# An attention and routed-experts kernel: the value output's transpose directly behind its product, the attention's addition one slot later, the scatters in two of four slots

## The chip, the cores and the metric

The kernel runs on one core of one Trainium2 chip. The metric is the device time of one execution in microseconds, from the launch to the last result written. A core has four computing engines that run at once, each through its own list of instructions in order: PE (TensorE, matrix products), DVE (VectorE), ACT (ScalarE) and POOL (GpSimd). SP (SyncE) starts most of the transfers, also in order. They wait for each other through semaphores only.

## What is computed

For 16 sequences of 512 tokens with 128 features, a causal attention with 16 heads of 8 features, then a layer of eight experts of which each token takes two. Cut to what matters:

```python
x = x + attention(layernorm(x))                  # 16 heads, causal softmax
#   out = softmax(q k^T / sqrt(8) + mask) v ;  out.reshape(B, -1, S)
#   result = einsum('bds,nhd->bsd', out, W_out)  # W_out is summed over n and h
h = layernorm(x)
probs = softmax(h @ Wr + br);  topw, topi = top_k(probs, 2);  topw /= topw.sum()
y_e = layernorm(h + (gelu(h @ Wi_e + bi_e) * sigmoid(h @ Wg_e + bg_e)) @ Wo_e + bo_e) * gamma_e + beta_e
x = x + sum over the two chosen experts of topw * y_e
```

## The kernel before

The program has three parts: the attention with everything up to the routing (the first 830 us), a short tail of that part, and the expert blocks (from about 878 us), which read the tokens sorted by expert. The change touches the first part only.

The attention works on groups of four heads; a batch is one sequence and has four groups, so there are 64 groups. The work around one group is laid out as a **slot**, a string of tokens in the table `SLOT`, one string for each of the four groups of a batch. `schedule()` walks through the strings and yields (kind, k, n); every engine walks through the same list `ORDER` and emits its own part of each token. So a token's place in the string sets its place in the list of each engine that has work for it, and nothing else does. What the tokens are:

- A0 to A5 (three groups ahead): PE computes scores q k^T of 128 queries (L619, the mask added by L623), DVE takes their negated row maximum (L759). There are two score buffers, so PE's A-step k waits for DVE's step k-2.
- mT, mE, mW, mR (two groups ahead): PE transposes the maxima, DVE copies them out, SP writes them to a scratch in HBM (L501) and, when that has landed, reads them back into a row of `q_stack` (L505). B0 of that group waits for it.
- B0 to B11 (one group ahead): PE computes the scores transposed (L636), ACT the exponentials (L717), POOL zeroes what the causal mask forbids (L591, `affine_select`).
- PV0 to PV3: PE multiplies the exponentials with the values (L649) into the one buffer `pv`. PV0 of a group waits until DVE has read `pv` of the group before.
- OT: DVE transposes `pv` into `o_t` (L772). RC: its reciprocal of the denominators (L777). ON: POOL scales the output (L597, L602), and SP stores it (L512).
- AR: SP loads the finished attention of a batch (L248). out: POOL adds it to `x_all` (L259). ln2, rs2, zn: statistics on DVE, the inverse deviation on POOL (L377), the normalised rows on POOL (L382). zT: PE transposes them (L396). LG, LGa, Ra to Rf, EX, CM: the router on PE, ACT and DVE; Rf writes the rows' places `dest`.
- S0 to S7: POOL scatters the batch's rows to the experts' regions with an indirect DMA each (L271).
- ln, rs1, xn, xT, Q, Ql, K, Kl, ST, V: the same for the layer norm and the projections ahead of the attention, two batches ahead. Kl is on DVE (L753); ST stores the keys and queries from SP (L446, L448); SR loads a group's keys and queries from SP (L455, L458), and that of slot 0 waits for the store of ST.

The waits that the steps below speak of:

```python
# PE, pv_part:      if kk == 0: ... pe.wait_ge(pv_read, n)
# DVE, OT:          dve.wait_ge(pv_written, n + 1)
#                   if n > 0: dve.wait_ge(on_done, n)
# POOL, out:        pool.wait_ge(att_loaded, 16 * 2 * (n + 1))
# PE, zT and xT:    pe.wait_ge(ln2_done, n + 1)   /   pe.wait_ge(ln1_done, n + 1)
```

`ln2_done` and `ln1_done` are set by POOL at the end of zn and xn.

Of the kernel before, what the change touches and what calls it, by code (L numbers as in the profile page):

```python
# [5 lines left out]
def attention_and_routed_experts(nc, x, w_qkv, w_out, wr, br, wi, bi, wg, bg, wo, bo, gamma, beta, out,  # L6
# [26 lines left out]
    with ctx:  # L33
        part = ctx

        def sb(name, shape, dt=F32):
            return part.enter_context(nc.sbuf_tensor(name, shape, dt))
# [4 lines left out]
        def sem(name):  # L42
# [85 lines left out]
        xn = sb("xn", [P, NT, D])  # L128
# [61 lines left out]


        SLOT = {
# [4 lines left out]
        }  # L197
        AHEAD = {"SR": 4, "A": 3, "mT": 2, "mE": 2, "mW": 2, "mR": 2, "B": 1, "PV": 0, "OT": 0, "RC": 0, "ON": 0}
        BATCH_OF = {"ln": 2, "rs1": 2, "xn": 2, "xT": 2, "Q": 2, "Ql": 2, "K": 2, "Kl": 2, "ST": 2, "V": 1, "XL": 0,
# [1038 lines left out]
```

## Time and profile before

| | |
|---|---|
| time, median of 3 runs | 1310.53 us (1308.95 to 1314.0) |
| the profiled execution: its time, its span | 1312.31 us, 1310.3 us |
| busy, share of the span | PE 84%, DVE 75%, POOL 60%, ACT 57% |
| granted TensorE clock, mean of the span | 0.954 of full speed |

The span runs from the first to the last instruction; 2.0 us of the execution's time lie outside it. A busy share is an average over parts of the program with different limits, so the stretches of the attention are read one by one below. Slots are numbered 0 to 3 in a batch. Where times of a slot are given, the slot begins with its PV0.

### The profile page before, as it was taken

To read this page: it belongs to the slowest core of one execution; us is meant where nothing else is said; L and a number is where in the kernel's file an instruction comes from. 1 tells how busy PE (TensorE), PEld (TensorE's weight loads), DVE (VectorE), ACT (ScalarE), POOL (GpSimd) and SP (SyncE) were. 2 spreads that over 40 slices of the span, in tenths; PEclk is the share of its full clock that TensorE was granted. 3 is DMA by queue.
4 is the path that set the end of the run, shared out by engine and by line. 5 is a ranking of instruction groups with operands and counts; after the bars stand their busy time and mean duration, and the time that the engine had idled before them with its cause. 6 is when DMAs were issued, how large, how long until landed. Compare 5 with 4: busy or idle time off the path is not lost. (4 is left out here: it accounts for less than half of the span.)

```text
span 1310.3 us, 27443 instructions
## 1 busy us (share of the span) xinstructions
PE 1104.3 (84%) x8654; PEld 830.9 (63%) x8654; DVE 987.5 (75%) x2802; ACT 740.5 (57%) x1663; POOL 787.8 (60%) x1453
## 2 busy tenths in 40 slices
PE   1699988988998988998989998329999999999920
PEld 0465555655665655655655654129999999999920
DVE  4566777777777777777777775357888888888849
ACT  0155545555555545555555555238888888888810
POOL 1146665765775765775775776554666666666630
PEclk9999999999999999999999999659999999999965
DMA  2334345334334334334324331341111111111138
GB/s 64 100 111 125 130 131 151 123 103 123 115 92 137 109 83 133 112 83 137 109 83 138 115 84 34 92 123 34 51 56 52 50 53 56 50 50 56 32 98 306
DMA packets 144413, 127.37 MB, mean 97 GB/s; under 512 B 71848, under 2 KB 104624, under 8 KB 144272
## 3 DMA queue, kind: packets, MB, share of 16 engines
q1 hardware_dynamic: 133328, 103.59, 27.2%
q0 software_dynamic: 8640, 17.84, 4.1%
q10 hardware_dynamic: 2304, 4.20, 0.8%
q8 instruction: 72, 1.18, 0.4%
q14 instruction: 69, 0.57, 0.1%
HBM read 71.13 MB, written 54.43 MB: 96 GB/s over the span
## 5 line engine op out<-in xcount | busy, mean ns | idle before, releaser
L717 ACT ACTIVATE probs<-st 128x384 f32<-128x384 f32 (+1 forms) x768 | 379.3, 525 | 317.1 <-PE st L636 314.9
L759 DVE TENSOR_REDUCE neg_max<-sa 128x2 fp32r<-128x1024 f32 (+3 forms) x384 | 390.9, 1030 | 184.2 <-PE sa L623 184.0
L591 POOL TENSOR_SCALAR_AFFINE_SELECT probs<-probs 128x128 f32<-128x128 f32 (+1 forms) x768 | 243.3, 332 | 165.6 <-ACT probs L717 158.1
L636 PE MATMUL st<-q_stack,k_pad 128*128 128x256 f32 (+2 forms) x1024 | 324.6, 391 | 15.8 <-DMA q_stack<-max_scratch 8.8
L619 PE MATMUL sa<-k_pad,q_stack 128*128 128x256 f32 (+2 forms) x1024 | 244.2, 341 | 14.0 <-DVE neg_max L759 8.3
L636 PEld LDWEIGHTS st<-q_stack,k_pad 128*128 128x128 f32 x1024 | 170.5, 191 | 117.4 <-ACT probs L717 64.7
L649 PE MATMUL pv<-probs,v_aug 128*32 128x512 f32 (+3 forms) x2048 | 168.6, 448 | 33.0 <-DVE o_t L772 26.1
L997 POOL DMA_INDIRECT y_scratch<-z,to_row x142 | 170.6, 1202 | 35.9 <-issue 35.9
L619 PEld LDWEIGHTS sa<-k_pad,q_stack 128*128 128x128 f32 x1024 | 157.9, 192 | 37.1 <-DVE neg_max L759 16.3
L1031 PE MATMUL up<-xt_hi,w_cur 128*128 128x256 f32 x568 | 167.8, 295 | 0.0
L1032 PE MATMUL up<-xt_lo,w_cur 128*128 128x256 f32 x568 | 161.7, 285 | 0.0
L1033 PE MATMUL up<-xt_hi,w_cur 128*128 128x256 f32 x568 | 161.4, 284 | 0.0
L1045 PE MATMUL y_ps<-wo_sb,hid 128*128 x1136 | 150.1, 282 | 0.0
L271 POOL DMA_INDIRECT rows_scratch<-xn,dest x128 | 129.1, 1008 | 24.4 <-issue 23.2
L991 POOL TENSOR_TENSOR inv_dev<-inv_dev,minus_half 128x2 f32<-128x2 f32 x71 | 75.8, 1067 | 106.2 <-DVE inv_dev L1151 106.1
L1045 PEld LDWEIGHTS y_ps<-wo_sb,hid 128*128 128x128 f32 x1136 | 138.8, 193 | 0.8
L1115 DVE SCALAR_TENSOR_TENSOR hid<-gate,gelu 128x512 f32<-128x512 f32 x142 | 97.8, 689 | 44.9 <-ACT gate L1085 44.9
L623 PE MATMUL sa<-maskneg,identb 128*128 128x128 bf16 (+1 forms) x768 | 124.7, 245 | 0.0
L1085 ACT ACTIVATE gate<-up,b_cur 128x256 f32<-128x256 f32 x284 | 122.3, 501 | 0.0
L1082 ACT ACTIVATE gelu<-up,b_cur 128x256 f32<-128x256 f32 x284 | 120.0, 485 | 1.6 <-PE up L1033 1.5
L649 PEld LDWEIGHTS pv<-probs,v_aug 128*32 128x32 f32 x2048 | 56.0, 111 | 100.8 <-POOL probs L591 51.8
L1031 PEld LDWEIGHTS up<-xt_hi,w_cur 128*128 128x128 f32 x568 | 109.8, 193 | 1.2 <-ACT w_cur L1068 0.4
(158 smaller groups left out, 1528.6 us busy)
## 6 DMA issues: line engine op xcount, KB each, us to landing
q_stack<-q_scratch SPq DMA_DIRECT2D x64, 256.0 KB, 2.6
k_pad<-k_scratch SPq DMA_DIRECT2D x256, 64.0 KB, 2.4
xg<-rows_scratch SPq DMA_DIRECT2D x71, 130.0 KB, 2.1
q_scratch<-q_hi SPq DMA_DIRECT2D x16, 512.0 KB, 3.1
k_scratch<-k_hi SPq DMA_DIRECT2D x16, 512.0 KB, 3.0
y<-y_scratch SPq DMA_DIRECT2D x16, 512.0 KB, 5.8
q_scratch<-q_lo SPq DMA_DIRECT2D x17, 256.0 KB, 3.2
k_scratch<-k_lo SPq DMA_DIRECT2D x17, 256.0 KB, 3.8
```

Of the source, the lines that this page charges most:

```text
L271: pool.indirect_dma_start(rows_d, bass.IndirectOffsetOnAxis(dest[:, n % 2, k:k + 1], 0), xn2[:, n % 2, k % NT, :], None).then_inc(rows_sto ...
L591: pool.affine_select(out=blk, in_=blk, compare_op=ALU.is_ge, fill=0.0, base=0, pattern=[[0, w], [1, P]], channel_multiplier=-1).then_inc(m ...
L619: nc.tensor.matmul(sa[:, s % 2, h // each, at:at + width], q_stack[:, g, i * P:(i + 1) * P], k_pad[:, G * g + j, 0:width], start=True, sto ...
L636: last = nc.tensor.matmul(st[:, t % 2, at:at + w], k_pad[:, G * g + j, kk * P:(kk + 1) * P], q_stack[:, g, S - w:S], start=True, stop=True)
L649: last = nc.tensor.matmul(pv[R * j:R * j + R, kk * P:S], v_aug[:, b % 2, kk, G * g + j, :], probs[:, n % 2, j, PT_OFF[kk]:PT_OFF[kk] + w], ...
L717: nc.scalar.activation(probs[:, n % 2, j, lo:lo + w], st[:, k % 2, at:at + w], ACT.Exp).then_inc(exp_done, 1)
L759: V.tensor_reduce(neg_max[:, n % 2, heads[0]:heads[-1] + 1, i], scores[:, :, 0:(i + 1) * P], AX.X, ALU.max, negate=True).then_inc(sa_read, 1)
L997: pool.indirect_dma_start(y2_d, bass.IndirectOffsetOnAxis(to_row[:, u, h:h + 1], 0), z[:, u % NR, h, :], None).then_inc(scattered[u % NR], 16)
L1031: nc.tensor.matmul(dst, lo, xt_hi[:, b2, :], start=True, stop=False)
L1032: nc.tensor.matmul(dst, hi, xt_lo[:, b2, :], start=False, stop=False)
L1033: last = nc.tensor.matmul(dst, hi, xt_hi[:, b2, :], start=False, stop=True)
L1045: last = nc.tensor.matmul(y_ps[h][:, :], hid[:, u % 2, c, h * P:(h + 1) * P], wo_sb[:, bass.ds(e * (FC * D) + c * D, D)], start=False, sto ...
```

## The change

Only the four strings of `SLOT` change. OT moves from behind B11 to directly behind PV3; RC from behind B11 to behind A5. out moves from slot 0 (behind B8) to slot 1 (behind PV0). The eight scatters of a batch, three in slot 1, three in slot 2 and two in slot 3, become four in slot 1 and four in slot 2. zn and xn go behind ON instead of ahead of it. Nothing is added or left out.

```diff
-            0: "... B8 out CM Re B9 PV1 PV2 PV3 mR B10 A5 Rf B11 OT RC ON",
-            1: "SR A0 B0 B1 PV0 S0 B2 A1 B3 mT mE A2 B4 mW S1 B5 A3 B6 B7 A4 ln2 B8 S2 B9 PV1 PV2 PV3 mR rs2 B10 A5 B11 OT RC zn ON",
-            2: "SR A0 B0 B1 PV0 S3 B2 A1 B3 mT mE A2 zT B4 mW S4 B5 A3 ln B6 B7 A4 LG B8 S5 B9 PV1 PV2 PV3 mR rs1 B10 A5 LGa B11 OT RC xn ON",
-            3: "SR A0 Ra B0 B1 PV0 S6 B2 ... EX xT B4 mW S7 B5 ... B9 PV1 PV2 PV3 K mR B10 A5 Kl ST B11 OT RC ON",
+            0: "... B8 CM Re B9 PV1 PV2 PV3 OT mR B10 A5 RC Rf B11 ON",
+            1: "SR A0 B0 B1 PV0 out S0 B2 A1 B3 mT mE A2 S1 B4 mW B5 A3 S2 B6 B7 A4 ln2 B8 S3 B9 PV1 PV2 PV3 OT mR rs2 B10 A5 RC B11 ON zn",
+            2: "SR A0 B0 B1 PV0 S4 B2 A1 B3 mT mE A2 S5 zT B4 mW B5 A3 ln S6 B6 B7 A4 LG B8 S7 B9 PV1 PV2 PV3 OT mR rs1 B10 A5 RC LGa B11 ON xn",
+            3: "SR A0 Ra B0 B1 PV0 B2 ... EX xT B4 mW B5 ... B9 PV1 PV2 PV3 OT K mR B10 A5 RC Kl ST B11 ON",
```

What stands in the lists, at three places. The lists of PE and of SP are the same before and after. First DVE's list in a slot 0 (`-` before, `+` after; `neg_max ... 128x4` is the maximum of A5, `slot` to `dest` is Rf):

```order
 L360 TENSOR_SCALAR xn<-id 128x4
-L759 TENSOR_REDUCE neg_max<-sa 128x4
+L772 STREAM_TRANSPOSE o_t<-pv 128x512
+L759 TENSOR_REDUCE neg_max<-sa 128x4
+L777 RECIPROCAL r_den<-o_t 128x16
 L364 TENSOR_TENSOR slot<-misc,slot 128x40
 L367 TENSOR_TENSOR tmp<-oh,slot 128x64
 L369 TENSOR_REDUCE dest_f<-tmp 128x8
 L373 CAST dest<-dest_f 128x8
-L772 STREAM_TRANSPOSE o_t<-pv 128x512
-L777 RECIPROCAL r_den<-o_t 128x16
 L759 TENSOR_REDUCE neg_max<-sa 128x2 x2
```

The transpose stood behind A5's maximum and the four operations of Rf; now it stands ahead of all of them, and the reciprocal between the two.

Second, POOL's list in a slot 1 with scatters, before, from the masks of B0 and B1 to the scaling of ON (L382 is zn):

```order
L591 AFFINE_SELECT probs<-probs 128x128 x2
L271 DMA rows_scratch<-xn,dest 69376x130
L591 AFFINE_SELECT probs<-probs 128x128 x3
L271 DMA rows_scratch<-xn,dest 69376x130
L591 AFFINE_SELECT probs<-probs 128x128 x3
L591 AFFINE_SELECT probs<-probs 128x256
L271 DMA rows_scratch<-xn,dest 69376x130
L591 AFFINE_SELECT probs<-probs 128x256
L377 TENSOR_TENSOR rstd<-rstd,minus_half 128x4
L591 AFFINE_SELECT probs<-probs 128x256 x2
L382 TENSOR_SCALAR xn<-x_all,nmean,rstd 128x128 x4
L597 TENSOR_TENSOR r_scale<-r_den,wsum 128x16
```

And the same slot after, its first part:

```order
L591 AFFINE_SELECT probs<-probs 128x128 x2
L259 TENSOR_TENSOR x_all<-x_all,att 128x512
L271 DMA rows_scratch<-xn,dest 69376x130
L591 AFFINE_SELECT probs<-probs 128x128 x2
L271 DMA rows_scratch<-xn,dest 69376x130
L591 AFFINE_SELECT probs<-probs 128x128 x2
L271 DMA rows_scratch<-xn,dest 69376x130
L591 AFFINE_SELECT probs<-probs 128x128 x2
L591 AFFINE_SELECT probs<-probs 128x256
L271 DMA rows_scratch<-xn,dest 69376x130
L591 AFFINE_SELECT probs<-probs 128x256
L377 TENSOR_TENSOR rstd<-rstd,minus_half 128x4
```

and its end:

```order
L377 TENSOR_TENSOR rstd<-rstd,minus_half 128x4
L591 AFFINE_SELECT probs<-probs 128x256 x2
L597 TENSOR_TENSOR r_scale<-r_den,wsum 128x16
L602 TENSOR_TENSOR o_n<-o_t,r_scale 128x128
L382 TENSOR_SCALAR xn<-x_all,nmean,rstd 128x128 x4
```

So zn now has the addition, a fourth scatter and both operations of ON ahead of it. Slot 2 changes alike, with no addition and with xn in the place of zn; slots 0 and 3 have masks and ON only.

## Rows read from the trace of the kernel before

**Rows 1.** Busy time by stretch: one slot 1, then ten whole batches.

```profile
core 0: us, PE busy (x) PEld busy (x) DVE busy (x) ACT busy (x) POOL busy (x), PEclk, DMA share, GB/s
518.87:528.84 9.97, 9.83 (x77) 6.20 (x78) 8.58 (x20) 5.07 (x11) 8.31 (x18) 1.00 0.32 83
...
261.50:746.54 485.04, 444.03 (x3411) 284.30 (x3411) 371.93 (x841) 263.04 (x541) 326.44 (x750) 1.00 0.37 110
```

**Rows 2.** Waits: total us, times, longest. Three of 300 to 800 us.

```profile
PE pv L649 <- DVE o_t L772: 18.0, 19, 1.7
...
PE pv L649 <- POOL probs L591: 4.1, 9, 1.7
...
POOL x_all L259 <- DMA att<-att_scratch: 31.0, 10, 3.9
```

**Rows 3.** Waits as in Rows 2, one of the whole span.

```profile
PE st L636 <- DMA q_stack<-max_scratch: 8.8, 12, 1.7
```

**Rows 4.** PE in time, one batch: start, length, instruction, [idle before <- releaser].

```profile
504.33 1.07 PE L649 MATMUL pv<-probs,v_aug 128*32 128x512 f32 x8 [0.74 <-DVE o_t L772]
...
516.46 0.73 PE L636 MATMUL st<-q_stack,k_pad 128*128 128x512 f32 x2 [0.34 <-DMA q_stack<-max_scratch]
518.87 1.07 PE L649 MATMUL pv<-probs,v_aug 128*32 128x512 f32 x8 [1.68 <-DVE o_t L772]
...
527.99 0.72 PE L636 MATMUL st<-q_stack,k_pad 128*128 128x512 f32 x2
528.84 1.07 PE L649 MATMUL pv<-probs,v_aug 128*32 128x512 f32 x8
...
531.64 0.61 PE L396 MATMUL misc<-ident,xn 128*128 128x128 f32 x4
...
543.18 0.61 PE L396 MATMUL misc<-ident,xn 128*128 128x128 f32 x4
```

**Rows 5.** DVE in time, the same batch: A5 and OT of slot 0.

```profile
515.32 0.69 DVE L759 TENSOR_REDUCE neg_max<-sa 128x4 fp32r<-128x512 f32 x1 [1.67 <-PE sa L623]
...
518.02 0.70 DVE L772 STREAM_TRANSPOSE o_t<-pv 128x512 f32<-128x512 f32 x1
```

**Rows 6.** One line of Rf, ten batches: ns min/median/max.

```profile
L367 DVE TENSOR_TENSOR tmp<-oh,slot x10: 224/281/1335, 322.0 to 758.4; 128x64 f32<-128x64 f32 x10
```

**Rows 7.** ACT, the same batch: the exponentials of B0 and B1, slot 1's group.

```profile
517.05 1.08 ACT L717 ACTIVATE probs<-st 128x512 f32<-128x512 f32 x2 [1.01 <-PE st L636]
```

**Rows 8.** POOL in time, the same batch: end of slot 0, slot 1.

```profile
516.09 1.27 POOL L259 TENSOR_TENSOR x_all<-x_all,att 128x512 f32<-128x512 f32 x1 [3.73 <-DMA att<-att_scratch]
...
519.39 0.52 POOL L602 TENSOR_TENSOR o_n<-o_t,r_scale 128x128 f32<-128x128 f32 x1
519.86 0.54 POOL L591 TENSOR_SCALAR_AFFINE_SELECT probs<-probs 128x128 f32<-128x128 f32 x2
520.57 1.01 POOL L271 DMA_INDIRECT rows_scratch<-xn,dest  x1 [0.16 <-issue]
...
527.22 1.04 POOL L377 TENSOR_TENSOR rstd<-rstd,minus_half 128x4 f32<-128x4 f32 x1
528.24 0.75 POOL L591 TENSOR_SCALAR_AFFINE_SELECT probs<-probs 128x256 f32<-128x256 f32 x2
529.00 1.73 POOL L382 TENSOR_SCALAR xn<-x_all,nmean,rstd 128x128 f32<-128x128 f32 x4
530.71 0.21 POOL L597 TENSOR_TENSOR r_scale<-r_den,wsum 128x16 f32<-128x16 f32 x1
```

**Rows 9.** SP in time: mR of slot 0, of two batches.

```profile
514.02 0.52 SPq L505 DMA_DIRECT2D q_stack<-max_scratch  x1
...
754.51 0.52 SPq L505 DMA_DIRECT2D q_stack<-max_scratch  x1
```

**Rows 10.** PE in time: B0 behind the second, one late B0, the last batch.

```profile
758.13 0.72 PE L636 MATMUL st<-q_stack,k_pad 128*128 128x512 f32 x2
...
236.47 0.74 PE L636 MATMUL st<-q_stack,k_pad 128*128 128x512 f32 x2 [0.95 <-DMA q_stack<-max_scratch]
...
804.92 0.50 PE L636 MATMUL st<-q_stack,k_pad 128*128 128x512 f32 x1 [0.35 <-ACT probs L717]
...
817.68 0.63 PE L396 MATMUL misc<-ident,xn 128*128 128x128 f32 x4 [0.81 <-POOL xn L382]
```

**Rows 11.** POOL in the tail: a scatter directly behind another.

```profile
864.96 0.95 POOL L271 DMA_INDIRECT rows_scratch<-xn,dest  x1 [0.30 <-issue]
```

4 rows, old and new, of the table SLOT are left out of this document.

## The prediction

> **What bounds the kernel now.** I read the table by stretch first. Ten whole batches take 485.04 us, 48.5 us each, with PE busy for 444.03 [rows 1]; a slot 1 has PE busy for 9.83 of 9.97 us, at the full clock. PE bounds the attention, and only what shortens PE's idle time, 4.1 us of a batch, can help. The list of waits says who holds PE: the transpose OT, 18.0 us in ten batches, and, to the same instruction, 4.1 us put down to POOL's masks [rows 2]. PV0's masks were written a slot earlier, so I count the 4.1 to OT as well: 22.1 us, 2.2 in a batch. PE in time shows where [rows 4]: 0.74 us ahead of slot 0's PV0, 1.68 ahead of slot 1's; the rest, about 0.2, is ahead of slot 3's, and none stands ahead of slot 2's. The other wait that the change aims at is POOL's for the loaded attention, 31.0 us in ten batches [rows 2]: 3.73 us in slot 0, then the addition [rows 8]. What counts there is who waits for POOL, and that takes POOL in time: in slot 1 it runs from ON at 519.39 to zn's end at 529.00 + 1.73 = 530.73 with hardly a gap, and PE's zT, which needs zn, starts at 531.64 [rows 8, 4]. So POOL has 0.9 us to spare in slot 1, and it is the second bound, in slots 1 and 2 only. The row of slot 1 puts its busy time at 8.31 us [rows 1]; the 0.16 ahead of each scatter come on top [rows 8].
>
> **The change part by part.** All in microseconds per batch, for the 13 batches (2 to 14) in whose slots scatters stand.
>
> *OT behind PV3.* In slot 0 DVE idles 1.67 us ahead of A5's maximum [rows 5]. PV3 has ended by then, and OT takes 0.70, so it fits into that gap and costs DVE nothing. OT's start at 518.02 was behind A5 and Rf [rows 5]. Without a wait PV0 follows B0 by 528.84 - 527.99 = 0.85; behind slot 0 it followed by 518.87 - 516.46 = 2.41 [rows 4]. Each wait of PE so hides about 0.12 of ordinary issue time, three in a batch: **gain 2.2 - 0.35 = 1.85**. Were the gap not there, OT would delay A5 by up to 0.70 and PE's A1 with it. RC goes from behind OT to behind A5 and costs the same there.
>
> *The addition out of slot 0.* One of its prices is Rf's product L367, median 0.281 but up to 1.335 us in the ten batches [rows 6]; the long one of this batch ran beside the addition of 516.09. The Trainium skill ("SBUF — State Buffer", section "Who interferes with whom") says that a vector operation with two SBUF inputs and a GpSimd operation that reads SBUF lock each other out for a whole instruction. By that rule moving the addition alone would give back up to 1.0 us of the wait ahead of slot 1's PV0. The row agrees. But it is the same wait that OT's move ends, and it is counted once: by the rule and by the row the sum is the same. DVE's operations beside the addition's new place read scores from PSUM. If they were held up too, PE would lose at most 1.27 us in slot 1, ahead of a wait for zn that is as long, below.
>
> *POOL's list in slot 1.* It now begins when the masks of B0 and B1 are done. Their exponentials end at 517.05 + 1.08 = 518.13 [rows 7], one mask more is 0.27 [rows 8]: 518.4, while PV0 would start at 516.46 + 0.85 = 517.31. Behind it stand the addition 1.27, four scatters at 0.16 + 1.01 = 1.17, six masks at 0.27, four at 0.38, the inverse deviation 1.04, ON 0.78 (0.21 and 0.52 and the issue between), zn 1.73 [rows 8]: 1.27 + 4.68 + 1.62 + 1.50 + 1.04 + 0.78 + 1.73 = 12.62. zn ends at 531.0, 13.7 after PV0. PE needs it 531.64 - 518.87 = 12.77 after PV0 [rows 4]. With 0.1 for the signal **PE waits 1.1 at zT**. The exponentials are not the limit anywhere: each is finished over 1 us before POOL's list comes to its mask.
>
> *POOL's list in slot 2.* POOL comes straight from zn: eight masks 2.16, four 1.50, four scatters 4.68, 1.04, ON 0.78, xn 1.73 as zn: 11.9. PE comes from zT to xT in 543.18 - 531.64 = 11.54 [rows 4], and 0.12 less without OT's wait. **PE waits 0.5 at xT.** Slot 3 has no scatter any more, and POOL catches up there; that relief is worth nothing, since nobody waited for POOL in slot 3. Together 1.6.
>
> *SP's chain in slot 0.* PE would come 0.74 - 0.12 = 0.62 earlier to slot 0. But B0 at its end waits for mR, whose place in SP's list is behind the load of the next batch's keys, which waits for the store behind Kl. Kl now has RC ahead of it, 0.2 later. In the batch shown B0 starts 516.46 - 514.02 = 2.44 after mR's issue and waits for it; in another it starts 758.13 - 754.51 = 3.62 after and waits for nothing [rows 4, 9, 10]. So there are batches without slack, which lose the 0.62 and 0.2 more, and batches with 1.2 of slack, which lose nothing. Bounds 0 and 0.8; I take **0.4 lost**, the middle, since both kinds are about as frequent.
>
> Per batch -1.85 + 1.6 + 0.4 = +0.15, for 13 batches **+2.0**.
>
> *Waits of PE that the new ones swallow.* B0's waits for mR are 8.8 us in 12 places [rows 3]; four of them lie in slots 1 and 2 ahead of a zT or xT, the largest 0.95 [rows 10], the others 0.90, 0.83 and 0.26 by the same view. PE would wait for POOL anyway: **-2.9**. *First batches*, without scatters: one OT wait of 0.74 goes, **-0.6**. *Last batch:* zT waits already 0.81 and starts at 817.68, with B0 at 804.92 [rows 10]. After, it is B0 + 1.96 (518.4 - 516.46) + 12.62 + 0.1 = 819.6: **+1.9**. The last two scatters leave the end of POOL's list, but the attention's last product does not wait for them.
>
> The sum is 2.0 - 2.9 - 0.6 + 1.9 = **+0.4**. The profiled execution took 1312.31 (span 1310.3 and 2.0 around it), which gives 1312.7; the median of the runs was 1310.53, 1.8 less: 1311.
>
> **The rivals.** A measurement of this kernel can tell about 0.5% from no change, 6.6 us.
>
> *POOL hides what it got (chance 0.24), faster.* If the waits at zT and xT don't come, because a scatter holds its successor less than its row says, or because the counted pieces overlap, the 1.6 a batch falls away: -21 us, 1290. For it speaks that spans on POOL are rough and their issue gaps unclear. Against it, starts alone already space mask, scatter and the next mask by 1.17. It decides when less than 1.1 of the 1.6 is left (0.5 x 13 = 6.5 us).
>
> *Scatters take longer when closer together (0.20), slower.* Directly behind another, a scatter takes 0.95 + 0.30 = 1.25 [rows 11] instead of 1.17; now two masks stand between two of them where three stood. With 1.25 for all eight, 0.64 a batch more, 8.3 us: 1319. It decides from 0.06 per scatter on. Against it: the masks between still cover the gap of 0.30 with one of 0.16.
>
> *The new waits are right, but slot 0's chain isn't 0.4 (0.10).* 0 or 0.8 in every batch: 1306 or 1316, both within 0.5%.
>
> **How the numbers follow.** The forecast, POOL's waits taking the place of OT's, has 0.46; its own range is 1305 to 1316 by the chain's bounds. Faster is the first rival and a little of the forecast, 0.25; slower the second and a little more, 0.21; same 0.54. The range leaves out the outer half of the first rival and of the second: 1298 to 1320.
>
> **What the profile would show.** Right: PE's wait for OT gone in all slots (below 3 us in total); instead a wait of PE's L396 for POOL's L382 of 0.8 to 1.4 at zT and 0.2 to 0.9 at xT, some 20 us in total; POOL's wait for the loaded attention gone; the addition 1.27 and A5's maxima not later; batches of 48.3 to 48.8 us. Wrong, if zn's wait is absent, if OT is held by something else (ON of the slot before, or PV3), if the addition in slot 1 delays DVE's maxima so far that PE waits at A2, or if mR comes later than 0.3 in slots 1 to 3.

## The result, and the profile after

The changed kernel takes 1303.91 us (median of 6 runs) against 1309.74 for the kernel before on the same chips. The ratio is 0.9951, 95% interval 0.9928 to 0.9975: faster by half a per cent, clear of the interval, where the sum had given +0.4 us. One of the six runs, 1805.15 us at a granted clock of 0.562, is left out of the ratio. The profiled execution took 1304.62 us, its span is 1302.7, against 1312.31 and 1310.3 before.

PE's waits after, 300 to 800 us (total, times, longest); they answer to [rows 2]:

```profile
PE misc L396 <- POOL xn L382: 18.4, 17, 1.5
...
PE st L636 <- DMA q_stack<-max_scratch: 2.7, 4, 1.2
```

The wait for OT is gone from the list, 22.1 us of it, and POOL's wait for the loaded attention too. A wait for zn and xn has come, as forecast. PE in time, the same batch as [rows 4]:

```profile
509.22 0.73 PE L636 MATMUL st<-q_stack,k_pad 128*128 128x512 f32 x2 [0.58 <-DMA q_stack<-max_scratch]
509.88 1.07 PE L649 MATMUL pv<-probs,v_aug 128*32 128x512 f32 x8
...
519.00 0.71 PE L636 MATMUL st<-q_stack,k_pad 128*128 128x512 f32 x2
519.64 1.06 PE L649 MATMUL pv<-probs,v_aug 128*32 128x512 f32 x8
...
524.08 0.63 PE L396 MATMUL misc<-ident,xn 128*128 128x128 f32 x4 [1.48 <-POOL xn L382]
...
536.02 0.63 PE L396 MATMUL misc<-ident,xn 128*128 128x128 f32 x4 [0.54 <-POOL xn L382]
```

The reader is to see two things. zT waits 1.48 us and xT 0.54 for POOL. And PV0 follows B0 by 509.88 - 509.22 = 0.66 and by 519.64 - 519.00 = 0.64, where I had taken 0.85 from [rows 4] for a start without a wait.

The listed waits for POOL are a little too short themselves. This is zT with the instruction ahead of it, first in the kernel before, then in the changed one:

```profile
531.52 0.28 PE L623 MATMUL sa<-maskneg,identb 128*128 128x128 bf16 x2
531.64 0.61 PE L396 MATMUL misc<-ident,xn 128*128 128x128 f32 x4
...
522.32 0.28 PE L623 MATMUL sa<-maskneg,identb 128*128 128x128 bf16 x2
524.08 0.63 PE L396 MATMUL misc<-ident,xn 128*128 128x128 f32 x4 [1.48 <-POOL xn L382]
```

It starts 0.12 behind that instruction before and 1.76 after, so 1.64 later, not 1.48. For xT the two distances are 0.13 and 0.82, 0.69 later. Together PE loses 2.3 us a batch to POOL.

DVE in time, what answers to [rows 5]:

```profile
506.73 0.72 DVE L772 STREAM_TRANSPOSE o_t<-pv 128x512 f32<-128x512 f32 x1 [0.40 <-PE pv L649]
507.85 0.69 DVE L759 TENSOR_REDUCE neg_max<-sa 128x4 fp32r<-128x512 f32 x1 [0.40 <-PE sa L623]
```

OT stands in the gap: of the 1.67 us idle ahead of A5, 0.40 are left on either side. POOL in time, what answers to [rows 8]:

```profile
510.97 0.29 POOL L591 TENSOR_SCALAR_AFFINE_SELECT probs<-probs 128x128 f32<-128x128 f32 x1 [0.19 <-ACT probs L717]
511.23 1.28 POOL L259 TENSOR_TENSOR x_all<-x_all,att 128x512 f32<-128x512 f32 x1
512.68 1.09 POOL L271 DMA_INDIRECT rows_scratch<-xn,dest  x1 [0.17 <-issue]
...
522.20 1.73 POOL L382 TENSOR_SCALAR xn<-x_all,nmean,rstd 128x128 f32<-128x128 f32 x4
...
534.14 1.73 POOL L382 TENSOR_SCALAR xn<-x_row,nmean,rstd 128x128 f32<-128x128 f32 x4
```

From the end of B1's mask (511.26) to zn's end (523.93) POOL works without a pause, but for 0.17 or 0.18 of issue ahead of each scatter, for 12.67 us, and to xn's end 11.94 more; the prediction had 12.62 and 11.9. Busy time by stretch, a slot 1, a slot 2, and ten batches (columns as [rows 1]):

```profile
509.88:519.64 9.76, 9.76 (x78) 6.17 (x77) 8.47 (x20) 5.88 (x13) 8.20 (x15) 1.00 0.31 85
519.64:532.53 12.89, 11.17 (x90) 7.50 (x90) 8.85 (x21) 6.38 (x14) 12.03 (x25) 1.00 0.27 74
...
254.28:738.96 484.68, 448.69 (x3412) 287.29 (x3411) 369.44 (x841) 263.22 (x541) 326.87 (x751) 0.99 0.37 111
```

Slot 1 is full on PE, slot 2 on POOL. Ten batches take 484.68 us where they took 485.04 [rows 1], almost nothing gained. In part two of their forty slots explain that, both slots 2, one shown here above an ordinary one:

```profile
325.36:341.28 15.92, 14.20 (x91) 9.67 (x90) 8.94 (x21) 6.45 (x14) 13.04 (x28) 0.79 0.20 60
375.30:388.19 12.89, 11.17 (x90) 7.49 (x89) 8.81 (x21) 6.37 (x14) 12.03 (x25) 1.00 0.24 74
```

In the first, TensorE ran in part at 1.2 GHz instead of 2.4 (mean grant 0.79), and the slot took 3.0 us longer; the other, at 711 us, is alike. In both the slot behind is 0.7 shorter (12.00 instead of 12.73), since POOL had caught up and xT did not wait, which leaves 2.3 us each, 4.6 in the ten batches. The kernel before has one such slot in its ten batches, 11.42 us instead of 9.97. What the engine did before its clock fell:

```profile
329.80 0.63 PE L396 MATMUL misc<-ident,xn 128*128 128x128 f32 x4 [1.48 <-POOL xn L382]
...
331.40:338.50 7.10, 7.00 (x40) 5.20 (x44) 3.56 (x12) 2.25 (x6) 5.32 (x12) 0.52 0.14 43
```

It had just waited 1.48 us for zn. Without these slots a batch takes 12.6 + 9.8 + 12.9 + 12.7 = 48.0 us after, and (485.04 - 1.45) / 10 = 48.36 before, 0.35 less.

The rest of the gain lies ahead of the ten batches. From the first PV0 to that of the third batch:

```profile
69.12:160.85 91.73, 86.86 (x662) 55.13 (x662) 63.80 (x114) 52.40 (x108) 56.32 (x151) 1.00 0.35 110
...
70.51:158.35 87.84, 85.84 (x661) 54.92 (x660) 63.81 (x114) 51.87 (x107) 56.26 (x152) 1.00 0.37 115
```

The first line is the kernel before, the second the changed one: 3.9 us less in two batches without a scatter. The two batches behind them give 3.5 and 1.2 (51.56 and 49.09 us before, 48.05 and 47.88 after; 1.5 of the 3.5 is a slot at a lower clock in the kernel before), the time ahead of the first PV0 takes 1.4 back, and from the ten batches' end on both take the same, 563.76 and 563.74. That is the 7.6 us by which the two spans differ.

### The profile page after: what moved, and what is told of

Read it like the earlier page. It is cut to its first block and busy times, and to the rows that moved or that the text cites. A ratio compares the mean times of both kernels' runs of the same rounds, so it can differ in the third digit from the quotient of the medians.

```text
span 1302.7 us, 27443 instructions
## 1 busy us (share of the span) xinstructions
PE 1107.2 (85%) x8654; PEld 834.2 (64%) x8654; DVE 985.0 (76%) x2802; ACT 740.7 (57%) x1663; POOL 788.2 (61%) x1453
## 5 line engine op out<-in xcount | busy, mean ns | idle before, releaser
L759 DVE TENSOR_REDUCE neg_max<-sa 128x2 fp32r<-128x1024 f32 (+3 forms) x384 | 395.0, 1037 | 143.2 <-PE sa L623 142.8
L1032 PEld LDWEIGHTS up<-xt_lo,w_cur 128*128 128x128 f32 x568 | 110.0, 194 | 0.0
```

Of the source, the lines that this page charges most:

```text
L759: V.tensor_reduce(neg_max[:, n % 2, heads[0]:heads[-1] + 1, i], scores[:, :, 0:(i + 1) * P], AX.X, ALU.max, negate=True).then_inc(sa_read, 1)
L1032: nc.tensor.matmul(dst, hi, xt_lo[:, b2, :], start=False, stop=False)
```

## The experiments

Theory 1: OT's move is worth about 2.7 us a batch, and POOL's longer lists in slots 1 and 2 take back 2.0 of them. Theory 2, suggested by the ten equal batches: what OT gives is lost to B0's transfer and to stretches of lower clock, and POOL's lists matter little. The measured times, each with the kernel before on the same chip; PE's waits in 250 to 740 us of each trace, about ten batches (a 0 says that the list has none; it has none below 0.2 us):

| kernel | median us | ratio (95%) | for OT | for zn, xn | B0 for mR |
|---|---|---|---|---|---|
| before | 1309 to 1311 | 1 | 22.1 | 0 | 3.5 |
| changed | 1303.91 | 0.9951 (0.9928 to 0.9975) | 0 | 19.0 | 2.7 |
| OT and RC only | 1289.88 | 0.9835 (0.9809 to 0.9861) | 0 | 0 | 9.9 |
| all but OT and RC | 1334.03 | 1.0166 (1.0132 to 1.0199) | 20.5 | 15.5 | 0.9 |
| changed, scatters 3, 3, 2 | 1278.59 | 0.9741 (0.9715 to 0.9768) | 0 | 1.1 | 3.8 |
| changed, zn and xn ahead of ON | 1300.28 | 0.9921 (0.9894 to 0.9949) | 0 | 9.0 | 9.7 |
| changed, addition in slot 0 | 1299.64 | 0.9924 (0.9898 to 0.9950) | 0 | 15.1 | 4.4 |
| scatters 3, 3, 2, addition in slot 0 | 1279.73 | 0.9765 (0.9731 to 0.9799) | 0 | 0.2 | 5.9 |
| scatters 2, 2, 4 | 1275.68 | 0.9736 (0.9707 to 0.9765) | 0 | 0 | 2.6 |
| 2, 2, 4 and Kl early | 1274.42 | 0.9732 (0.9704 to 0.9759) | 0 | 0 | 0 |
| 2, 2, 4, Kl early and CM behind PV1 | 1265.56 | 0.9657 (0.9642 to 0.9672) | 0 | 0 | 2.5 |

### OT and RC alone

```diff
 (against before; the same in all four slots)
-... PV1 PV2 PV3 mR B10 A5 Rf B11 OT RC ON
+... PV1 PV2 PV3 OT mR B10 A5 RC Rf B11 ON
```

> The kernel before with OT directly behind PV3 and RC behind A5, and nothing else moved. Theory 1 (POOL takes the gain back): in the changed kernel PV0 follows B0 by 0.65 us in every slot, where it followed by 0.85 to 2.41 before, 2.7 us a batch in all, and PE then waits 1.48 at zT and 0.54 at xT for POOL. With POOL's list as before, zn should be ready over 1 us ahead of zT, so the 2.7 stay: 1270 to 1285 us, no wait of L396 for L382 in the steady batches, batches of 45.7 us. Theory 2 (the next transfer takes it back): ten steady batches took 485.04 us before and 484.68 after, so what OT gives is lost in slot 0's chain to B0 and in stretches of lower clock; then this kernel takes 1300 to 1306 us like the changed one, with more wait at B0.

Measured 1289.88 us, faster than the changed kernel by 1.2%. Theory 2 falls in its main part: OT's gain stays when POOL's lists are left alone. Theory 1's 1270 to 1285 is missed by 5 us, and the waits point to B0: PE's first wait in 250 to 740 us is now

```profile
PE st L636 <- DMA q_stack<-max_scratch: 9.9, 12, 1.4
```

against 2.7 in the changed kernel, and no wait of L396 is listed. With OT alone, ON still stands behind zn and xn, SP stores ON's result before it loads and writes for the next groups, and B0 gets its maxima late; the run that moves ON alone, below, tests this.

### All but OT and RC

```diff
 (against changed)
-... PV3 OT mR rs2 B10 A5 RC B11 ON zn
+... PV3 mR rs2 B10 A5 B11 OT RC ON zn
```

> The changed kernel with OT and RC back behind B11: only the addition, the scatters and the places of zn and xn are changed against the kernel before. Theory 1: POOL's longer lists in slots 1 and 2 cost 1.5 us at zT and 0.4 at xT per batch in 13 batches, and nothing is gained: 1325 to 1338 us, with waits of L396 for L382. Theory 2: POOL's lists cost little, 1306 to 1314 us.

Measured 1334.03, as theory 1 has it. Both waits stand side by side:

```profile
PE pv L649 <- DVE o_t L772: 20.5, 31, 1.4
PE misc L396 <- POOL xn L382: 15.5, 18, 1.5
```

What the other edits do is so shown without OT: +1.7%.

### The changed kernel with the scatters back in three slots

```diff
-            1: "... PV0 out S0 B2 ... A2 S1 B4 mW B5 A3 S2 B6 ... B8 S3 B9 ...
-            2: "... PV0 S4 B2 ... A2 S5 zT ... ln S6 B6 ... B8 S7 B9 ...
+            1: "... PV0 out S0 B2 ... B4 mW S1 B5 ... B8 S2 B9 ...
+            2: "... PV0 S3 B2 ... B4 mW S4 B5 ... B8 S5 B9 ...
+            3: "... PV0 S6 B2 ... B4 mW S7 B5 ...
```

> The changed kernel with the scatters back in three slots (3, 3, 2). One scatter less in slots 1 and 2 is 1.17 us less ahead of zn and again ahead of xn. Theory 1: PE's wait at zT falls from 1.48 to about 0.3 and that at xT to 0, 1.7 us a batch: 1280 to 1290 us. Theory 2: 1300 to 1306 us, as the changed kernel.

Measured 1278.59, 25 us less than the changed kernel and 1.4 below the range of theory 1. The waits:

```profile
PE st L636 <- DMA q_stack<-max_scratch: 3.8, 5, 1.4
...
PE misc L396 <- POOL xn L382: 1.1, 7, 0.2
```

One scatter less in each of two slots takes PE's wait for POOL from 19.0 to 1.1 us in ten batches. That is the answer to where the gain of the changed kernel went. No stretch of lower clock is left in these ten batches either.

### The changed kernel with zn and xn ahead of ON

```diff
-... B11 ON zn      -... B11 ON xn
+... B11 zn ON      +... B11 xn ON
```

> The changed kernel with zn and xn ahead of ON again. Theory 1: zn and xn end 0.78 us earlier against PE; the wait at zT falls from 1.48 to 0.7, that at xT stays at about 0.5, since POOL's list between the two is as long: 0.78 a batch, 1292 to 1297 us. Theory 2: 1300 to 1306 us.

Measured 1300.28, 3 us above theory 1's range and at the lower edge of theory 2's. The waits bear out theory 1's mechanism but show a second one. The wait for zn and xn did fall by 10 us, as theory 1 says, but B0's grew by 7:

```profile
PE st L636 <- DMA q_stack<-max_scratch: 9.7, 13, 1.5
PE misc L396 <- POOL xn L382: 9.0, 16, 0.7
```

So the place of ON is an exchange: 0.78 us of POOL's time ahead of zn against an earlier start of SP's chain.

### The changed kernel with the addition in slot 0

```diff
-            0: "... A4 B8 CM Re ...          -            1: "... B1 PV0 out S0 B2 ...
+            0: "... A4 B8 out CM Re ...      +            1: "... B1 PV0 S0 B2 ...
```

> The changed kernel with the addition back in slot 0; scatters still four and four. Theory 1 (POOL's list ahead of zn sets PE's wait at zT): 1.27 us less in slot 1's list, zT's wait 1.48 to about 0.2, xT's stays 0.5: 1287 to 1291 us. Rival: the addition in slot 0 keeps POOL waiting for the loaded attention, ON and SP behind it come later, and PE waits more at B0, so that nothing is gained: 1298 to 1306 us with B0 waits over 9 us in ten batches.

Theory 1's 1287 to 1291 was missed; at 1299.64 the rival was right about the time, though its sign, B0 waits over 9 us, was not there (4.4). PE waits 15.1 us for zn and xn instead of 19.0. POOL around slot 1 of the same batch, and PE's PV0:

```profile
508.02 1.27 POOL L259 TENSOR_TENSOR x_all<-x_all,att 128x512 f32<-128x512 f32 x1 [3.56 <-DMA att<-att_scratch]
510.64 0.53 POOL L602 TENSOR_TENSOR o_n<-o_t,r_scale 128x128 f32<-128x128 f32 x1
...
521.37 1.73 POOL L382 TENSOR_SCALAR xn<-x_all,nmean,rstd 128x128 f32<-128x128 f32 x4
...
509.11 1.06 PE L649 MATMUL pv<-probs,v_aug 128*32 128x512 f32 x8
```

The addition waits in POOL's list until 508.02, and the masks and ON behind it come late: the second half of ON starts at 510.64, 1.53 after PV0, where in the changed kernel it starts 0.57 ahead of it (509.31 and 509.88). zn ends 523.10 - 509.11 = 13.99 after PV0 in this batch, and 523.93 - 509.88 = 14.05 in the changed kernel. So here the addition costs slot 1's list about the same whether it stands in that list or makes it start late; over the ten batches PE waits 3.9 us less for zn and xn with it in slot 0.

### OT early, ON ahead of zn and xn, the rest as before

```diff
 (against OT and RC alone)
-... B11 zn ON      -... B11 xn ON
+... B11 ON zn      +... B11 ON xn
```

> OT early, zn and xn behind ON, scatters 3, 3, 2 and the addition in slot 0: against the kernel with OT alone moved (1289.9 us) only zn and xn go behind ON; against the one with the scatters back in three slots (1278.6 us) only the addition goes back. If ON ahead of zn and xn is what frees SP and ends most of the B0 waits (9.9 us in ten batches with OT alone), this takes 1277 to 1283 us with B0 waits under 5 us. If the addition's place is what did it, 1286 to 1291 us with B0 waits of 8 to 10 us.

Measured 1279.73, B0's waits 5.9 us: ON's place gives 10 us over OT alone, the addition's place the 1.1 us between this and 1278.59, which these runs don't resolve. With this kernel the whole change is split into single steps, in this order: OT and RC 0.9835, ON ahead of zn and xn 0.9765, the addition 0.9741, the scatters into two slots 0.9951.

### Two, two and four scatters

```diff
 (against changed; all else as there)
+            1: "... PV0 out B2 ... mW S0 B5 ... B8 S1 B9 ...
+            2: "... PV0 B2 ... mW S2 B5 ... B8 S3 B9 ...
+            3: "... PV0 S4 B2 ... mW S5 B5 ... A4 S6 Ql B8 S7 B9 ...
```

> The changed kernel with two scatters in slot 1, two in slot 2 and four in slot 3, the addition in slot 1. With the scatters 3, 3, 2 the wait at zT was down to about 0.2, and it took 1278.6 us. Theory 1: that rest goes, 0.3 a batch: 1273 to 1278 us, no wait of L396 for L382. Rival: POOL in slot 3 gets 9.4 us of work and delays masks or ON, SP's loads of slot 0 come later, and B0's waits grow: 1279 to 1285 us.

Measured 1275.68, as theory 1 has it, and no wait of L396 for L382 is listed in 250 to 740 us. A short one is left: zT starts 0.33 to 0.35 and xT 0.21 to 0.23 behind the instruction ahead of it, against 0.12 or 0.13 in the kernel before. Slot 3's POOL takes four scatters without a listed wait of PE for it.

### Kl and ST early in slot 3

```diff
 (against the one above)
-            3: "... K mR B10 A5 RC Kl ST B11 ON"
+            3: "... K mR B10 Kl ST A5 RC B11 ON"
```

> As the kernel with two, two and four scatters, and in slot 3 Kl and the store ST ahead of A5 and RC. DVE idles 1.25 us ahead of A5 there, so Kl costs A5 about 0.4 us and comes 0.8 us earlier. If slot 0's chain from the keys' store to B0 (waits of 3.8 us in ten batches with scatters 3, 3, 2) hangs on Kl, those waits fall below 2 us and the time by 1 to 4 us against the kernel without this edit. If it hangs on the landing times alone, no difference beyond 1 us.

PE's waits in 250 to 740 us, all that the list has:

```profile
PE misc L292 <- DVE chosen L355: 8.2, 11, 0.8
PE sa L619 <- DVE neg_max L759: 3.9, 11, 0.4
PE st L636 <- ACT probs L717: 2.6, 11, 0.2
```

B0's wait is gone, from 2.6 us: slot 0's chain does hang on Kl, as the waits have it. The medians differ by 1.3 us, in the expected direction but inside what the intervals leave open, so the time does not show it.

### The router's product later

```diff
 (against the one above)
-            0: "... A4 B8 CM Re B9 PV1 PV2 PV3 OT ...
+            0: "... A4 B8 Re B9 PV1 CM PV2 PV3 OT ...
```

> As the kernel with two, two and four scatters and Kl early, and in slot 0 the router's product CM behind PV1 instead of behind B8. PE waits 0.75 us at CM for DVE's choice in every batch (7.5 us in ten batches in all kernels so far). If PE's own waits are all that is left to gain in the attention, the 0.75 comes off in 13 to 14 batches: 1264 to 1266 us. If the wait only moves on, to Rf behind it or to the B0 of slot 0, the time stays at 1273 to 1275 us.

Measured 1265.56, as forecast. The first of the three waits is gone, and 8.9 us with it; B0 waits again, 2.5 us:

```profile
PE sa L619 <- DVE neg_max L759: 3.9, 11, 0.4
PE st L636 <- ACT probs L717: 2.6, 11, 0.2
PE st L636 <- DMA q_stack<-max_scratch: 2.5, 3, 1.2
```

This is the fastest kernel of the study, 3.4% below the kernel before.

## Why the prediction was wrong

The mechanism that it forecast is the one that happened: OT's wait goes, POOL's takes its place. Sizes in its balance were off, and with them the sign of the sum. One more row of the kernel before bears on the first of them, the OT ahead of slot 2's PV0:

```profile
527.99 0.71 DVE L772 STREAM_TRANSPOSE o_t<-pv 128x512 f32<-128x512 f32 x1
```

- **OT behind PV3, gain 1.85 a batch: this is the step that failed.** The words were "Without a wait PV0 follows B0 by 528.84 - 527.99 = 0.85". That start did wait: the OT shown above ended at 528.70, and PV0 began 0.14 later; the list of waits has no entry for it. Without OT's wait PV0 follows by 0.64 to 0.67 in every slot of the ten batches after. Counted against 0.65, PV0 came 26.0 us late in the ten batches before, 2.6 a batch, of which 22.1 were listed: 0.2 in each slot 2 was not, and a little under 0.1 in each of the others. I took 0.12 off each listed wait as ordinary issue time, where something had to be added.
- **First batches, -0.6:** too little, by the same step. I counted one listed wait; the first two batches, in which no scatter takes anything back, became 3.9 us shorter. 0.8 of it is a wait of B0 in the second batch that is gone as well.
- **DVE's gap ahead of A5** was as read: A5's maximum still starts 0.40 behind OT's end in slot 0, waiting for PE.
- **The addition.** That both edits claim one wait, and that it is counted once, held. That its new place in slot 1 costs 1.27 us of POOL's list held too; but its old place cost POOL nearly as much, since it made the list start late. The worth of the move alone is 1.1 us here, unresolved.
- **POOL's lists** were right to 0.05 us, 12.67 and 11.94. Yet PE loses 1.64 at zT and 0.69 at xT instead of 1.1 and 0.5, together 2.3 for 1.6 (2.0 by the list of waits). Most of that is the first step again: PV0 comes 0.2 sooner in each slot, and PE reaches zT and xT sooner by that. So in a batch with scatters the 0.75 that OT gave on top of the forecast went to POOL nearly whole. The rival in which POOL hides its work did not happen; the one in which scatters take longer when closer did not either (1.17 each, as before).
- **SP's chain in slot 0, 0.4 lost:** too much, and in a batch with scatters this is what turned the sign. The B0 at slot 0's end starts 11.59 behind PV0 where it does not wait; over ten batches the excess over that is 2.9 us before and 3.8 after, 0.1 a batch. I had left out that ON ahead of zn and xn starts SP's chain earlier in slots 1 and 2; the runs price ON's place at 10 us in the kernel without the other edits of POOL. In slot 0 the chain hangs on Kl, as I said.
- **Waits that the new ones swallow, -2.9:** the two largest in a slot 1, 0.95 and 0.90, became 0.43 and nothing. What the term gave as a whole these runs don't separate.
- **The last batch** was as forecast: zT starts 809.81 - 795.40 = 14.4 us behind B0, for 14.7, after a wait of 3.78.
- **TensorE's clock** had no term. Stretches at the lower clock cost 4.6 us of ten batches after and 1.5 before. Both of those after begin just behind a wait of 1.48 at zT, a wait that the change brought; the kernels whose waits for zn and xn are gone have none between 250 and 740 us. So part of what POOL took back came by the clock. How often such a wait brings a stretch is open: eight of the ten waits at zT brought none.
- **The sum.** Per batch 0.15 was forecast and -0.35 came out without the slots at the lower clock: -2.6 for OT, +2.3 for POOL, +0.1 for the chain, and most of the rest a wait of B0 in one slot 1 (0.90) that is gone. The medians show -5.8 in all (interval -3.3 to -9.4), for +0.4. How large it came out is in part luck: 1.5 us of the profiled pair's 7.6 is a slot at the lower clock early in the kernel before, 1.4 the other way a stretch at a clock of 0.81 ahead of the first PV0 after.

The forecast's range held the time (1298 to 1320), by errors that cancelled in most batches; its own narrower range, 1305 to 1316, did not. And the time moved the other way, clear of the measurement's interval.

## What to carry to other kernels

When one engine is full, count its period between two fixed instructions and compare it with a stretch that cannot wait; a list of waits leaves out those of a few tenths. Here 3.9 of 26.0 us were not in the list, and a start that had waited, taken for one that had not, turned 2.6 a batch into 1.85. An engine that is 60% busy over the span can still be the bound of two slots in four: before work is put together, add up its list from the instruction that starts it to the one that somebody waits for. And move one thing at a time: of four edits here one gave 1.6%, one 0.7%, one nothing to be measured, and the last took 2.1% back.

## What the runs showed of the hardware

An indirect scatter of 128 rows holds POOL's list for about 1.17 us, up to 1.3 for the first of a slot (0.16 to 0.18 of issue, 0.97 to 1.09 of execution), with two masks between two of them as with three.

The vector product L367 took 0.224 to 1.335 us before [rows 6]. In the changed kernel, with the addition elsewhere, all twelve between 255 and 800 us took the same:

```profile
L367 DVE TENSOR_TENSOR tmp<-oh,slot x12: 336/340/342, 266.2 to 795.6; 128x64 f32<-128x64 f32 x12
```

Before, which of the two started first decided: where the product began 0.02 us behind the addition (465.81 and 465.79, 661.56 and 661.54) it took 1.33, until the addition's end; where it began 0.05 to 0.10 ahead of it (565.02 and 565.07, 322.04 and 322.14) it took 0.22 and 0.23.

The granted clock of TensorE fell for single slots in the middle of a stretch in which PE is over 90% busy (0.79 for the slot at 325 us, 3.0 us longer). In the eleven traces there are ten such stretches between 100 and 755 us, and each begins during, or within 2 us behind, a wait of PE of 1.2 to 2.3 us; most waits of that length bring none.
